# First maxima, three value loads and the query loads moved from the attention stage's start into the local stage, with new orders of all engines

### What is the reference?

```python
x = x + attn_a(layernorm(x))     # 16 heads of 16; each query sees 44 keys: offsets 0..40, 96, 128, 384 back
x = x + ffn(layernorm(x))        # 8 groups of 512 tokens: (x W1^T + b1) W2^T + b2, no nonlinearity between
x = x + attn_b(layernorm(x))     # rotary, full softmax attention over 2048 keys, 16 heads of 16
x = x + ffn(layernorm(x))
# B, T, C = 2, 2048, 256; float32
```

### What was edited?

The row maxima of the first group over three chunks are made in the local stage (step `known`), on a slot of the "ahead" banks, and their rows are loaded there. The values of chunks 0 to 2 are loaded in the local stage too; `vg` becomes a tile that lives through both stages, and until then it houses small tiles of the local stage (`sc`, `a0`, `red`, `far_w`, `fart`, `hmask`, `pbias`). `sj` leaves the room of `qs`, so that the queries can be loaded as soon as they are stored. The masked logits stay in PSUM (the tile `lg` goes). In the attention stage the keys of the last chunk are loaded first, and one of the five rounds of maxima is gone. The orders of SyncE, GpSimd, TensorE, ScalarE and VectorE in the local stage are written anew.

```diff
+    0:fold_load.0-7 1:load_head.0 0:fold_load.8-11 0:skew_out.0 0:load_v96.0 0:skew_out.1 0:skew_in.0 0:load_v64.0
...
-    2:skew_in.6 3:load_v64.0 2:skew_in.7 0:store_values.0 3:skew_out.0-1 3:load_v96.1 3:skew_in.0-1 3:skew_out.2-3
-    1:store_values.0 2:load_angles.0 3:skew_in.2-3 3:load_keys.0 3:skew_out.4-5 3:load_v64.1 3:skew_in.4-5 3:load_keys.1
-    3:skew_out.6-7 3:skew_in.6-7 3:load_tail.0 3:load_angles.0 2:store_values.0 3:store_values.0
...
+    3:load_queries.0 2:skew_out.4-5 2:skew_in.4-5 3:load_v96.0 2:skew_out.6-7 2:skew_in.6 0:store_values.0 3:load_v64.0
+    2:skew_in.7 3:skew_out.0 2:load_tail.0 3:skew_in.0 3:skew_out.1 3:load_v96.1 1:store_values.0 3:skew_in.1 3:skew_out.2
+    2:load_angles.0 3:load_v64.1 3:skew_out.3 3:skew_in.2 3:load_keys.0 3:skew_in.3 3:skew_out.4-5 3:skew_in.4-5
+    3:load_keys.1 3:skew_out.6-7 3:skew_in.6-7 3:load_tail.0 2:store_values.0 3:load_angles.0 3:load_values.0-2
+    3:store_values.0 3:known.0
...
-EARLY_LOADS = KEY_LOADS + 16 * 2 * (1 + len(Q_STACK))
+EARLY_LOADS = KEY_LOADS + 16 * 2
+QUERY_LOADS = 16 * 2 * len(Q_STACK)
+
+
+def load_values(eng, D, A, g):
+
+    first = TILES * g
+    dst = A["vg"][:, H * VW * first:H * VW * (first + TILES)].rearrange("p (k n) -> p k n", k=TILES)
+    eng.dma_start(dst, D["vb_d"][first * P:(first + TILES) * P, :].rearrange("(k p) n -> p k n", p=P)).then_inc(A["v_ld"][g], 16)
+
+
+def load_max_rows(eng, A, slot, loaded):
+
+    for t in range(2):
+        eng.dma_start(A["qs"][half(t, KROWS, SROWS), slot, :, :].rearrange("a p c -> a (p c)"),
+                      A["nmt"][PARTS * MAXIMA * t:PARTS * MAXIMA * (t + 1), :]).then_inc(loaded, 16)
...
-        sj = A["qs"][:, :, :, :].rearrange("p g a n -> p (g a n)").bitcast(F32)[:, 0:J * SLOT].rearrange("p (j n) -> p j n", j=J)
+        sj = sb("sj", [P, J, SLOT], F32)
...
-        lg = sb("lg", [P, 8, J], F32)
-        red = sb("red", [P, 2, 3, 8], F32)
-        far_w = sb("far_w", [P, 2, 8, J - NEAR], F32)
+        small = A["vg"][:, KC * len(BANKS) * CH + 8 * P:KC * len(BANKS) * CH + 8 * P + 224]
+        red = small[:, 0:48].rearrange("p (b k h) -> p b k h", b=2, k=3)
+        far_w = small[:, 48:96].rearrange("p (b h f) -> p b h f", b=2, h=8)
...
-        sc = sb("sc", [P, KC * len(BANKS), CH], F32)
-        a0 = sb("a0", [P, 8, P], F32)
+        sc = A["vg"][:, 0:KC * len(BANKS) * CH].rearrange("p (i n) -> p i n", i=KC * len(BANKS))
+        a0 = A["vg"][:, KC * len(BANKS) * CH:KC * len(BANKS) * CH + 8 * P].rearrange("p (h n) -> p h n", h=8)
...
+        def ahead_slot(u):
+
+            return u + (u >= KNOWN_AT)
+
+        def ahead_bank(n):
+
+            return PS[:, AHEAD_BANKS[n % len(AHEAD_BANKS)], :]
...
-                        load_queries(sp, D, A, A["early_ld"])
                     else:
                         load_keys(sp, I, D, A, NG - 2, NG - 1, A["later_ld"])
+                elif what == "load_queries":
+                    for parity in range(2):
+                        sp.wait_ge(qparts_stored[parity], 16)
+                    load_queries(sp, D, A, A["query_ld"])
+                elif what == "load_values":
+                    sp.wait_ge(l_ps, NG * UNITS)
+                    if i == NG - 2:
+                        sp.wait_ge(pv_ps, NG * UNITS)
+                    sp.wait_ge(vb_stored, 16 * (i + 1))
+                    load_values(sp, D, A, i)
+                elif what == "known":
+                    sp.wait_ge(ahead_read, KNOWN_AT + 1)
+                    sp.wait_ge(A["query_ld"], QUERY_LOADS)
+                    load_max_rows(sp, A, 0, A["known_ld"])
...
+                    need(pe, ahead_read, KNOWN_AT - len(AHEAD_BANKS) + 1)
+                    pe.wait_ge(known_step, NM_STEPS)
+                    pe.transpose(ahead_bank(KNOWN_AT)[:, 0:P // 2].bitcast(F16),
+                                 nmp[:, :, :, :, :].rearrange("p z t a m -> p (z t a m)"), identb[:, :]).then_inc(ahead_ps, 1)
...
-                    logits = lg if u == 0 else bank
+                    logits = bank
...
+                    dve.wait_ge(ahead_read, KNOWN_AT)
+                    for part in range(NM_STEPS):
+                        need(dve, known_step, part)
+                        negative_maxima(dve, A, 0, NG - 1, part).then_inc(known_step, 1)
+                    dve.wait_ge(known_step, NM_STEPS)
+                    dve.tensor_tensor(A["known"][:, :, :], nmp[:, 0, :, 0, :], nmp[:, 0, :, 1, :], ALU.add).then_inc(known_step, 1)
+                    dve.wait_ge(ahead_ps, KNOWN_AT + 1)
+                    dve.tensor_copy(A["nmt"][:, :], ahead_bank(KNOWN_AT)[0:PARTS * 16, 0:P // 2].bitcast(F16)).then_inc(ahead_read, 1)
...
-    ROUNDS = [(0, 0, NG - 1), (0, HG, NG)] + [(x, x, NG) for x in range(1, ITERS)]
+    ROUNDS = [(0, HG)] + [(x, x) for x in range(1, ITERS)]
...
-            load_values(0)
+                load_max_rows(sp, A, ROUNDS[r][1], neg_ld)
+
             load_keys(sp, I, D, A, NG - 1, NG, A["last_ld"])
+            load_values(sp, D, A, NG - 1)
+            sp.dma_start(ident[:, :], I["ident"]).then_inc(ident_ld, 16)
             max_rows(0)
-            for g in range(1, NG):
-                load_values(g)
-            sp.dma_start(ident[:, :], I["ident"]).then_inc(ident_ld, 16)
-            max_rows(1)
             sp.dma_start(wo[:, :, :], I["wo_b"].rearrange("g p n -> p g n")).then_inc(final_ld, 16)
...
             pe.wait_ge(A["later_ld"], KEY_LOADS)
-            max_rows(0)
-            pe.wait_ge(neg_ld, NEG)
+            pe.wait_ge(A["known_ld"], NEG)
```

More of the change, by code:

```diff
@@ L133 @@
[L133 to L142, removed]
@@ L148 @@
[L148 to L152, removed]
@@ L153 @@
-    3:turn.6 3:ahead.21-22 3:pv.6 3:ahead.23 3:turn.7 3:ahead.24-25 3:pv.7 3:ahead.26 3:y.1 3:ahead.27-28 3:t_turn.0
-    3:ahead.29 3:ffn.0-1 3:ahead.30-32 3:t_turn.1 3:ahead.33-34 3:values.0 3:ahead.35-36 3:qk.1 3:ahead.37-38 3:values.1
-    3:ahead.39-41
+    -1:turn.0-1 0:h_turn.0-1 -1:k.0-1 -1:v.0-1 0:k.0 0:q.0 0:v.0 0:fold.0 0:v.1 0:products.0-1 0:k.1 0:norm.0 0:fold.1
+    0:products.2-3 0:fold.2 0:products.4-5 0:fold.3 0:products.6 0:fold_out.0 0:q.1 0:products.7-8 0:fold.4-5 0:products.9-11
@@ new lines @@
+    2:pv.6 1:values.0-1 2:turn.7 3:products.14 3:logits.2 2:pv.7 3:products.15 2:y.0-1 3:products.16 3:turn.0 3:products.17
+    3:logits.3 3:pv.0 3:products.18 2:t_turn.0 3:products.19 2:ffn.0-1 3:products.20-21 3:turn.1 3:pv.1 3:products.22-23
+    3:logits.4 2:t_turn.1 2:qk.1 3:logits.5 3:turn.2 3:pv.2 2:values.0 3:ahead.0 3:logits.6 2:values.1 3:ahead.1 3:turn.3
+    3:ahead.2-5 3:pv.3 3:ahead.6-9 3:logits.7 3:ahead.10 3:turn.4 3:ahead.11-15 3:pv.4 3:ahead.16-17 3:turn.5 3:ahead.18-19
+    3:pv.5 3:ahead.20-23 3:y.0 3:known.0 3:ahead.24 3:turn.6 3:ahead.25 3:pv.6 3:ahead.26 3:turn.7 3:ahead.27-28 3:pv.7
@@ L156 @@
+    3:ahead.29 3:y.1 3:ahead.30-31 3:t_turn.0 3:ahead.32-33 3:ffn.0 3:ahead.34 3:ffn.1 3:ahead.35-36 3:t_turn.1 3:ahead.37
+    3:values.0 3:ahead.38 3:qk.1 3:ahead.39 3:values.1 3:ahead.40-41
 """
 ACT_ORDER = """
-    -1:guess.0 -1:normalise.0 -1:take.0-1 0:h_guess.0 0:h_norm.0 0:h_take.0-1 -1:k.0-1 -1:v.0-1 0:norm.0 0:k.0 0:q.0 0:v.0
-    0:scores.0 0:v.1 0:k.1 0:q.1 1:h_guess.0 0:scores.1-2 1:h_norm.0 0:soft.0 1:h_take.0-1 0:fold_out.0 0:scores.3 0:soft.1-2
-    0:scores.4 0:norm.1 1:k.0 1:q.0 0:soft.3 0:scores.5 0:turn.0 0:fold_out.1 0:soft.4 0:pv.0 0:turn.1 0:pv.1 1:v.0
@@ L166 @@
[L166 to L175, removed]
+    -1:guess.0 -1:normalise.0 -1:take.0-1 0:h_guess.0 0:h_norm.0 0:h_take.0-1 -1:k.0-1 0:norm.0 -1:v.0-1 0:k.0 0:q.0 0:v.0-1
@@ new lines @@
+    2:k.1 1:soft.4 1:pv.0 1:turn.1 1:pv.1 2:scores.0 0:t_guess.0 1:soft.5 2:q.1 1:turn.2 1:pv.2 3:h_guess.0 0:t_norm.0
+    0:t_take.0 1:soft.6 3:h_norm.0 1:turn.3 1:pv.3 0:t_guess.1 1:turn.4 2:scores.1 1:soft.7 1:pv.4 2:scores.2 0:t_norm.1
+    3:h_take.0 0:t_take.1 3:h_take.1 2:soft.0 1:turn.5 0:rotate.0 0:last.0 3:k.0 2:soft.1 1:pv.5 0:rotate.1 2:scores.3
+    1:turn.6 1:pv.6 0:rotate.2 0:last.1-2 1:turn.7 2:soft.2 0:values.0 1:pv.7 2:scores.4 0:values.1 3:q.0 2:soft.3 2:turn.0
+    0:rotate.3 0:last.3 2:pv.0 2:scores.5 2:turn.1 1:t_guess.0 3:v.0 2:soft.4 1:t_norm.0 2:soft.5 2:pv.1 1:t_take.0 3:v.1
@@ new lines @@
+    3:scores.0 2:turn.2 3:k.1 2:pv.2 2:turn.3 2:soft.6-7 2:pv.3 2:turn.4 3:scores.1 2:pv.4 3:q.1 1:t_guess.1 2:turn.5
+    1:t_norm.1 2:pv.5 3:scores.2 1:t_take.1 3:soft.0 2:turn.6 1:rotate.2 3:soft.1 2:pv.6 2:turn.7 1:values.0 1:last.2
+    1:values.1 2:pv.7 1:rotate.3 3:scores.3 3:soft.2 1:last.3 2:t_guess.0 3:turn.0 2:t_norm.0 2:t_take.0 3:soft.3 3:scores.4
+    3:pv.0 3:turn.1 2:t_guess.1 3:scores.5 2:t_norm.1 2:t_take.1 3:soft.4 3:pv.1 3:turn.2 2:rotate.2 3:soft.5 2:rotate.3
+    2:last.2 2:values.0 2:last.3 3:pv.2 3:soft.6 3:turn.3 3:pv.3 3:soft.7 2:values.1 3:turn.4 3:pv.4 3:turn.5 3:pv.5 3:turn.6
@@ L176 @@
+    3:pv.6 3:turn.7 3:pv.7 3:t_guess.0 3:t_norm.0 3:t_take.0 3:t_guess.1 3:t_norm.1 3:t_take.1 3:rotate.2 3:values.0-1
+    3:rotate.3 3:last.2-3
 """
 DVE_ORDER = """
```

(78 more changed lines are left out.)

97 lines of the change are left out of this document (44 added, 53 removed).

### What did one profiled run look like?

One profiled execution on the slowest core, in us unless ns is written; L12 is line 12 of the kernel. 1 busy time (PEld: TensorE's weight loads), 2 busy tenths in 40 slices (PEclk: granted clock), 3 DMA queues, 4 the chain that ended last, 5 costly groups with the idle time before them and its releaser, 6 DMA issues. The chain is left out here.

```text
span 654.8 us, 12739 instructions; the slowest of 8 cores (645.8 to 654.8 us)
## 1 busy us (share of the span) xinstructions
PE 552.3 (84%) x4647; PEld 264.6 (40%) x4647; DVE 457.1 (70%) x921; ACT 340.9 (52%) x949; POOL 297.7 (45%) x357
## 2 busy tenths in 40 slices
PE   1799799999989989898868898582698999999994
PEld 0463435464545446435445344350122222222453
DVE  2089968897888879696845866666485997991213
ACT  3312445555668556567464211311478668779842
POOL 7069979999988999689931120101000000000001
PEclk9999899999999999899888555776599999999997
DMA  8950189778745777668799860004520000000000
GB/s 269 261 154 1 38 221 236 205 192 175 198 128 151 202 195 179 158 156 216 210 178 214 173 175 2 1 2 120 135 75 5 2 1 2 1 1 3 1 1 33
DMA packets 48377, 76.39 MB, mean 117 GB/s; under 512 B 6064, under 2 KB 36024, under 8 KB 48312
## 3 DMA queue, kind: packets, MB, share of 16 engines
q1 hardware_dynamic: 42556, 71.56, 43.9%
q10 hardware_dynamic: 5760, 4.03, 2.0%
HBM read 42.89 MB, written 24.25 MB: 103 GB/s over the span
## 5 line engine op out<-in xcount | busy, mean ns | idle before, releaser
L712 POOL TENSOR_TENSOR ks<-ks,kT 128x512 f32<-128x512 f32 x168 | 202.2, 1236 | 41.7 <-ACT ks L1062 26.1
L1656 ACT ACTIVATE c_pr<-ps_s 128x1024 f32<-128x1024 f32 x128 | 127.1, 1031 | 50.8 <-PE ps_s L1520 49.3
L1145 DVE TENSOR_TENSOR ks<-PSa,kT 128x512 f32<-128x512 f32 x184 | 114.8, 678 | 3.9 <-PE PSa L811 3.8
L1677 DVE TENSOR_REDUCE mx<-ps_m 128x1 f32<-128x512 f32 x172 | 104.3, 678 | 17.7 <-PE ps_m L390 17.7
L811 PE MATMUL PSa<-ks,qs 128*32 128x512 f32 x704 | 100.3, 617 | 13.6 <-DVE ks L1145 6.9
L1478 POOL TENSOR_TENSOR x_own<-x_own,c_bc 128x512 f32<-128x512 f32 x2 | 2.5, 1268 | 188.7 <-ACT c_xn L322 188.7
L1538 PE MATMUL ps_o<-c_pr,c_vg 128*32 128x256 f32 x1024 | 83.1, 398 | 1.3 <-ACT c_ou L1635 1.0
L1218 DVE TENSOR_REDUCE mx<-PSa 128x1 f32<-128x512 f32 x84 | 52.2, 682 | 17.8 <-PE PSa L390 17.8
L1086 ACT ACTIVATE PSa<-PSa,red 128x44 f32<-128x44 f32 x192 | 52.6, 283 | 20.0 <-DVE red L1273 20.0
L1520 PE MATMUL ps_s<-qs,ks 50*128 50x512 f16 x256 | 52.0, 402 | 7.9 <-DMA qs<-nmt 7.9
L1093 ACT COPY a<-PSa 128x512 f32<-128x512 f32 x64 | 34.6, 591 | 37.2 <-PE PSa L909 37.2
(11 more groups left out here) (180 smaller groups left out, 833.3 us busy)
## 6 DMA issues: line engine op xcount, KB each, us to landing
skew<-band SPq DMA_DIRECT2D x64, 256.0 KB, 4.7
own<-skew SPq DMA_DIRECT2D x64, 256.0 KB, 4.7
tail_room<-in_W SPq DMA_DIRECT2D x16, 256.0 KB, 6.9
tail_room<-in_W2T SPq DMA_DIRECT2D x16, 256.0 KB, 7.7
tail_room<-vr SPq DMA_DIRECT2D x12, 256.0 KB, 5.1
vb_d<-vb SPq DMA_DIRECT2D x4, 544.0 KB, 7.5
c_vg<-vb_d SPq DMA_DIRECT2D x4, 544.0 KB, 7.6
ks<-in_x_tok SPq DMA_DIRECT2D x4, 512.0 KB, 4.5
```

The source lines that it names most:

```text
L712: pool.tensor_tensor(prod_p[:, n % RING, :], qT[:, c, :], kT[:, c, col:col + CH], ALU.mult).then_inc(prod_p_ready, 1)
L1145: dve.tensor_tensor(prod_d[:, n % RING, :], PS[:, Q_BANK[c], :], kT[:, c, col:col + CH], ALU.mult).then_inc(prod_d_ready, 1)
L1656: act.activation(pr[:, kt % PR_RING, 2 * pair:2 * pair + 2, :], s_pair(n), ACT.Exp, scale=exp_scale).then_inc(p_ready, 1)
L1677: dve.tensor_reduce(mx[:, x, t, m, chunk:chunk + 1], m_bank(slot), AX_X, ALU.max).then_inc(m_read, 1)
```

### How long did it take before?

| | us |
|---|---|
| median of three runs | 661.7 (659.34 to 664.07) |
| the profiled execution's own time | 656.62 |
| its span, slowest core | 654.8 (cores 645.8 to 654.8) |
| TensorE matmul busy | 552.3 (84%) |
| VectorE busy | 457.1 (70%) |
| ScalarE busy | 340.9 (52%) |
| GpSimd busy | 297.7 (45%) |

### Faster or slower?

Run time went up by 3.2%.

The changed kernel takes 684.75 us (median of 4 runs, 681.76 to 688.16) against 662.88 us for the kernel before beside it: a ratio of 1.0316, 95% interval 1.024 to 1.0392. It is slower by 3.2%, where 653 us was forecast.

What follows compares the result with a forecast made beforehand. The prediction took the kernel around the change as bound by the hand-over to attention; 6.5 + 3 - 1 = 8.5 us of gain made 661.7 into 653 us, 8 times in 10 between 645 and 660.

Steps and rivals of the forecast that it cites:

- the new orders: Rewritten step orders of all engines: counted as zero in the sum, with a wide spread.
- The rival: Local stage: in-order engines wait some 3 us more per chunk, ending at 666 us; slower by over 1% had chance 0.06.
- hand-over chain: Before attention: serial store wait, value and key loads, maxima rows; shortened, TensorE could start at about 453 us, not 463.48.
- the third key step: Attention start, the step needing the fourth chunk's keys, at 467.15 us before: to come 6 to 7.5 us earlier.
- The keys set that step: Attention start: once the chain is shortened, the landing of the fourth chunk's keys sets the third key step.
- the forecast landing: Attention start: keys issued 452.9 to 456.6 us, without the value load ahead, land at 459.5 to 461 us.
- The six query loads: Local stage, SyncE's queue: 5.22 us ahead of the last chunk's first band store; loading earlier frees 0 to 5, taken 3.
- the added maxima steps: Local stage, VectorE: known maxima add about 1.5 us of small steps amid idle time, counted as 1 us lost.

### Why was the prediction wrong?

The forecast was 653 us, a gain of 8.5 us, in which the new orders of all engines counted "as zero, with a wide spread". The kernel took 684.75 us, 3.2% more than the 662.88 us before.

**The step that failed: the new orders counted as zero.** They are the main cause of the outcome. The kernel before with nothing changed but its five order strings (in which order each engine, and the DMA-issuing SyncE, does its steps) took 1.0484 times as long (1.0416 to 1.0551), 691.58 us. In it the full attention began 28.4 us later and was as long as before, so the orders cost their time in the local stage, the part ahead of the full attention. The change with the old order strings took 0.9865 times as long (0.9812 to 0.9918). The product of the two, 1.034, is close to the whole change's 1.0316. The forecast gave no reason for a zero, and the profile gave one against it: an order says which engine waits for which other, and in the stretch from 100 to 300 us GpSimd was busy for 183 of 200 us and TensorE for 186 (core 3), so that there was little room to catch up an added wait. In the changed kernel they were busy for 152 and 166. That the lack of room is why the loss stayed is a reading; no run gave these engines more room.

**The rival was the right mechanism at less than half its size.** It was named: engines that run strictly in order, with some 3 us more of waiting in each of the four chunks, 666 us. That is 12 us; the local stage lost 29.7 (attention began at 481.6 us in the median core, before at 451.9), more than 7 us a chunk. The chance given to slower by over 1%, 0.06, went with the small size: 666 us is within 1% of 661.7.

**Who loses it.** Both halves of the orders do. By the median span of the cores with a mean granted clock of 0.91 or more, SyncE's new order alone cost 13.5 us over the change with all old orders, the new orders of the four compute engines alone 17.9, all together 25.1; the first two rest on 10 and 14 cores and are rough. SyncE's now issues three pieces of feed-forward weights, instead of one, ahead of a store of the band (the local attention's weights, which go through DRAM), and chunk 2's tokens 13.3 us later, at 118.03 instead of 104.71. The larger part of the compute engines' loss is made before chunk 2's softmax: new orders up to there and old ones behind cost 21.4 us, old ones up to there and new ones behind 5.3. By the slowest core the second of these is dearer, 1.0115 times the kernel before where the change with all old orders took 0.9865, so a loss in the later part isn't ruled out.

**What is not its cause.** None of three single waits that the traces named carries it. Two more buffers for GpSimd's far sums (the weighted values of the distant offsets) took away the 12.1 us that it waited ahead of them between 100 and 220 us, and it waited 21.4 us instead of 14.0 us for TensorE to take its products: 669.3 us against 670.6. An earlier load of the tokens took VectorE's wait for them away, and on some cores it waited for the band's store instead: 663.3 against 659.0. Product steps put between the maximum and the weights on VectorE took 6.5 us of its waiting for exponentials, and 5.7 us of waiting for TensorE came in their place: 668.2 against 663.4. The Trainium skill (Perfetto Trace Analysis, Optimization Strategy) advises to find the gaps of the engine that one optimizes, see what it waits for there, and make that start sooner or end faster. These three runs did so on GpSimd and VectorE and gained nothing; other waits grew by 7.4 us on GpSimd in the first and by 5.7 us on VectorE in the third. Which places in the new compute orders would have to be undone stays open: the runs give the half of the stage and the loss of each half of the orders, not the step.

**What was right.** The attention stage's start was a hand-over chain, and the change shortened it: from the first issue of the stage to the third key step 8.7 us instead of 14.3, a gain of 5.6 us where 6 to 7.5 were forecast, and the whole stage 193.3 us instead of 199.6. The keys set that step, as forecast: TensorE waited 4.78 us for them, and the step came at 495.35, 5.0 us behind the end of their issue (486.62 + 3.72), where the forecast landing was 2.9 to 4.4 us behind it.

**What was right by luck.** The change with the old orders comes to 652.6 us (661.51 x 0.9865), almost the 653 forecast, but one term of that sum was misread. The six query loads were to free 3 us of SyncE's queue, as they stood directly ahead of the last chunk's first band store. The stores behind them were the fifth and sixth of eight: on core 2 the first went at 304.13 us and these at 342.64. With the change and the old orders the queue was free 3.2 us before these stores went, and they came 37.4 us after the first instead of 38.5: a gain of 1.1 us, and the last chunk's last maximum on VectorE came 69.1 us after its first, as before. What the added maxima steps cost, forecast at 1 us, no run tells by itself. The attention stage as a whole made up for it: it gained 6.8 us, more than its third step.

### What carries over to other kernels?

A written order of in-order engines is a change of its own, with its own price (here 1.0484 by itself): keep it apart from a change of transfers, time each alone, and don't enter it in a sum as zero without a reason. Look first at the engines with the least room in the stretch (here GpSimd and TensorE, busy for 183 and 186 of 200 us): there an added wait may be hard to catch up. And where engines hand work to each other through a few buffers, the wait that the trace names may be where the delay shows and not what makes it; taking away three of them alone gained nothing here, so test such a fix by the time and not by the wait. Before you price the queue time of a transfer, look whether what stands behind it was ready: 5.13 us of query loads held the stores behind them up by only 1.1.

### What did the runs show of the hardware?

TensorE's granted clock in the stretch from 100 to 300 us was 1.00 on core 3 of the kernel before, TensorE busy for 186 of 200 us, and 0.94 on core 3 of the changed one, busy for 166. The clock is not what makes the loss: with nothing but the orders changed, core 3 had a granted clock of 1.00 from 100 to 220 us, and TensorE was busy there for 98.08 us, where the same core of the kernel before had 113.53. What the lower clock costs elsewhere, and whether the waits lowered it, was not measured. That core with the orders alone (stretch, length, busy PE, PEld, DVE, ACT, POOL with instructions, clock, DMA share, GB/s):

```profile
100.00:220.00 120.00, 98.08 (x1009) 51.15 (x1007) 88.75 (x194) 62.06 (x266) 94.88 (x116) 1.00 0.76 166
```

The same stretch on core 2 with the change and the old orders, the fastest kernel here, with SyncE's new order, and with the new compute orders:

```profile
100.00:220.00 120.00, 113.38 (x1152) 62.26 (x1152) 101.65 (x220) 72.22 (x304) 111.92 (x133) 1.00 0.80 183
```

```profile
100.00:220.00 120.00, 109.48 (x1069) 59.97 (x1067) 96.00 (x209) 68.42 (x285) 104.77 (x127) 0.96 0.73 172
```

```profile
100.00:220.00 120.00, 100.52 (x974) 53.07 (x972) 87.13 (x188) 61.78 (x268) 95.47 (x117) 0.97 0.63 162
```

The busy share of the DMA engines does not tell the kernels apart: in this stretch it was 0.73 to 0.81 on the eight cores of the kernel before and 0.70 to 0.90 on those of the changed one. What they moved does: 180 to 184 GB/s before, 157 to 171 in the changed kernel. Which of the two, the slower transfers or the engines that ask for them later, comes first is not shown by these rows.
